# A centred query weight with a transposed input, and six units of the second expert weight converted inside the first expert steps

## The chip, the cores and the metric

The kernel runs on one core of one Trainium2 chip. The time is device microseconds of one launch; of several runs the median counts. Lower is better.

## The reference

One layer of cross attention and one mixture of experts, on 4 sequences of 512 tokens with 256 features, so N = 2048 tokens:

```python
x = x + xattn(layernorm(x), ctx, ctx, mask, ...)     # first half
x = x + ffn(layernorm(x), gate_w, w1, w2)            # second half
# xattn, 16 heads of 16: eps_ln = 1e-6, eps_k = 1e-6
qh = split(LN(q @ wq) * g + b); kh, vh likewise from ctx
q1 = relu(qh) + eps_k;  k1 = relu(kh) + eps_k
kv = k1^T v;  z = 1 / (q1 . sum(k1) + eps_k)
out = LN((q1 kv z) @ dense_w + dense_b) * g + b
# ffn: 8 experts, the two best of each token, softmax over the two
h = relu(x @ w1[e]^T);  y = h @ w2[e]^T;  out = sum of gate * y
```

The layer norm of the input has eps 1e-5 and no gain. It stands ahead of `q @ wq`, which is itself normalised with eps 1e-6: the query is normalised twice.

## The kernel before, in words

Everything lies in SBUF; the 2048 tokens are 16 tiles of 128. Each engine has its own program, and semaphores join them. There are five stretches.

**Pass 1** (`pass1`, `step1`) multiplies the context with the joined key and value weight, normalises, and builds the small key-value matrices of the four sequences (`kvbd`). Beside it the first expert weight (8 units, one for each expert, each 128 x 2048 f32) is loaded on ScalarE's queue, and the sums of squares of its units are taken (`sum_squares`, L676). VectorE also takes mean and variance of the input (L1055, L1061).

**Pass 2** (`pass23(..., step2, LAG2)`, 22 unrolled steps) makes the query and the attention. In step t each engine works on other tiles of the pipeline. VectorE normalises the input tile t (L1111), TensorE transposes it (L463), ScalarE copies it out (L746); TensorE multiplies tile t-1 with the query weight (L523); VectorE takes its statistics (L960, L962), ScalarE the root (L671), VectorE the reciprocal (L969) and `-mean*rs` (`shift`, L974), ScalarE normalises (L667); TensorE transposes (L463), ScalarE applies gain, bias and relu (L757), VectorE adds eps_k (L1095); TensorE multiplies with `kvbd` (L536), and VectorE divides (L1102, L1107, L1117). `keep_busy` (L475) issues three matmuls of 512 columns in each step whose result nobody reads.

In the same steps the first expert weight is converted: each unit becomes a scaled leading f16 part and an f16 rest. One step does half a unit (1024 of 2048 columns). The leading half 0 is made by ScalarE straight from the f32 (L691) and its rest by VectorE (`rest`, L993). For half 1 POOL first scales the raw half in place (L884), ScalarE casts it (L688), and POOL subtracts (L891). A unit's parts lie where the unit before it lay raw, so `leading` of unit k waits until both rests of unit k-1 are there (`wlo_done`). POOL also adds beta to the residual in each step (L877).

Between the passes ScalarE takes four sums of squares, and the attention rows are moved between partitions by DMA (`spread`).

**Pass 3** (`step3`, LAG3, 24 unrolled steps) does the dense layer, its norm, the residual, the second norm, the router's logits and the top two (L1160, L1175). In steps 9 to 20 it converts units 0 to 5 of the second expert weight, half a unit in each step: ScalarE L698, then one step later VectorE L1000 (`rest2`). SyncE's queue stores two row tiles in each step and in step 17 (NT + 1) issues the loads of units 6 and 7, 1 MB each, ahead of the later stores.

**Routing** is one chain on VectorE: positions of the tokens, then for each of the two choices `in_row` (L1253), `in_tile` (L1255) and `carry` (L1257), from which TensorE makes the slot table (L594). ScalarE takes the last two sums of squares, scales and casts units 6 and 7 (L821, L824), and POOL subtracts (L918). Then POOL gathers the rows of the first tiles (L928, L930).

**Expert steps** (`pass4`, `step4`, 39 steps of 128 slots, sorted by expert): in step j TensorE transposes the rows of tile j+2, and interleaves the second layer of tile j (L635, L636) with the first layer of tile j+1 (L624 to L626), eight blocks of each. The hidden values of tile j+1 come in two halves: ScalarE takes relu to f16 (L834), VectorE the rest (L1299); the second layer of the next step waits for each half (`hlo_done`). ScalarE and VectorE also scale the result (L843, L1309), VectorE copies the transposed rows (L1292), and POOL gathers and adds to the output (L930, L942). TensorE waits once, ahead of the first second layer, for all conversions (`wlo_done`, SPLIT + 2).

## Time and profile before

| | |
|---|---|
| median of 3 runs | 510.39 us (507.0 to 511.28) |
| profiled execution | 508.21 us, its span 506.4 us |
| busy in the span | PE 393.5, DVE 284.6, POOL 229.2, ACT 213.1 us |
| mean granted TensorE clock | 0.883 |
| pass 1 ends, pass 2 ends | about 66.5 us, 144.7 us |
| pass 3 ends | about 227.4 us |
| first expert matmul | 264.8 us |

The span is the time from the first to the last recorded instruction; 1.8 us of the execution lie outside it. A granted clock of 1.00 is 2.4 GHz and 0.50 is 1.2 GHz. Rows of the timeline give the start in us, the busy time, engine, line, operation and operands, `xN` where N instructions are merged, and in brackets how long the engine had been idle and who released it. A row of a window gives its bounds, its length, busy us and instructions of PE, PEld, DVE, ACT and POOL, then the granted clock, the DMA share and GB/s. A row of a group gives busy us and mean ns, then the idle time before it.

### The profile page before, as it was taken

Reading aid. Unit: us, or ns where it says so; the run is one execution under the profiler, and the core shown is the slowest. Engines: PE = TensorE matmul, PEld = TensorE weight load, DVE = VectorE, ACT = ScalarE, POOL = GpSimd, SP = SyncE. Lnnn points to the kernel's source line nnn. Section 1 sums busy time; section 2 is a strip of 40 time slices with the busy share of each in tenths; the row PEclk is TensorE's granted clock in tenths of the full one; section 3 lists DMA queues with packets and bytes.
Section 4 is the critical chain, followed back from the end, with each engine's and each line's share of the span. In section 5 each row is a group of like instructions: output and inputs, shape, how many; then the busy total and the mean of one; then the engine's idle time right before and its main releaser. Section 6 shows DMA issues by size and latency. Waiting matters only on the chain. (4 is left out here: it accounts for less than half of the span.)

```text
span 506.4 us, 11357 instructions
## 1 busy us (share of the span) xinstructions
PE 393.5 (78%) x3348; PEld 279.7 (55%) x3348; DVE 284.6 (56%) x826; ACT 213.1 (42%) x421; POOL 229.2 (45%) x281
## 2 busy tenths in 40 slices
PE   6776457765759787681129999999999999999980
PEld 2333234644535454441128777777777777777750
DVE  2899769899825589968963333433334333343330
ACT  0676635666764767646302223222232222322220
POOL 0454629576223436430722555455454555544421
PEclk9999758899878879955558999999999999999995
DMA  6888920011263111440001232322332223332221
GB/s 203 279 266 288 345 109 1 2 41 42 70 220 147 53 63 64 157 145 1 0 21 34 43 53 46 52 43 44 44 53 53 44 43 47 51 53 44 32 27 16
DMA packets 22609, 42.28 MB, mean 84 GB/s; under 512 B 3393, under 2 KB 17090, under 8 KB 21410
## 3 DMA queue, kind: packets, MB, share of 16 engines
q1 hardware_dynamic: 12770, 23.01, 13.6%
q0 software_dynamic: 7488, 10.23, 12.7%
q10 hardware_dynamic: 2304, 8.39, 5.2%
q8 instruction: 33, 0.54, 0.5%
q14 instruction: 14, 0.11, 0.1%
HBM read 29.95 MB, written 9.57 MB: 78 GB/s over the span
## 5 line engine op out<-in xcount | busy, mean ns | idle before, releaser
L1299 DVE SCALAR_TENSOR_TENSOR x_sb<-bank,x_sb 128x512 f16<-128x512 f32 x78 | 54.0, 692 | 143.6 <-ACT x_sb L834 143.6
L626 PE MATMUL bank<-x_sb,w_sb 128*128 128x128 f16 x624 | 124.2, 222 | 0.0
L624 PE MATMUL bank<-x_sb,w_sb 128*128 128x128 f16 x624 | 124.1, 222 | 0.0
L625 PE MATMUL bank<-x_sb,w_sb 128*128 128x128 f16 x624 | 123.6, 221 | 0.0
L834 ACT ACTIVATE x_sb<-bank 128x512 f16<-128x512 f32 x78 | 46.6, 597 | 180.4 <-PE bank L626 180.4
L635 PE MATMUL bank<-w_sb,x_sb 128*128 x312 | 118.8, 382 | 0.1
L942 POOL DMA_INDIRECT out<-x_sb,row_sb x39 | 62.1, 1593 | 59.6 <-DVE x_sb L1309 56.5
L636 PE MATMUL bank<-w_sb,x_sb 128*128 x312 | 85.0, 273 | 0.0
L624 PEld LDWEIGHTS bank<-x_sb,w_sb 128*128 x624 | 61.5, 99 | 41.2 <-issue 7.4
L625 PEld LDWEIGHTS bank<-x_sb,w_sb 128*128 x624 | 61.7, 99 | 3.1
L626 PEld LDWEIGHTS bank<-x_sb,w_sb 128*128 x624 | 61.4, 98 | 1.1
L930 POOL DMA_INDIRECT x_sb<-x_rows,grow_sb x39 | 39.5, 1013 | 29.8 <-POOL grow_sb L928 29.0
L475 PE MATMUL bank<-ident 128*128 128x512 f16 x126 | 42.8, 460 | 0.0
L486 PE MATMUL bank<-wkv_sb,x_sb 128*128 128x512 f32 x64 | 31.7, 629 | 4.8 <-DMA x_sb<-in_ctxT 4.8
L523 PE MATMUL bank<-wq_sb,work 128*128 128x256 f32 x64 | 21.5, 468 | 17.1 <-ACT work L667 16.1
L635 PEld LDWEIGHTS bank<-w_sb,x_sb 128*128 128x128 f16 x312 | 30.0, 96 | 4.6 <-issue 0.6
L463 PE MATMUL bank<-c_sb,work 128*128 128x128 f32 x96 | 22.1, 319 | 12.2 <-DVE work L1111 4.7
L928 POOL COPY grow_sb<-work 128x1 uint32 (+1 forms) x39 | 26.8, 687 | 9.1 <-DVE work L1275 5.8
L636 PEld LDWEIGHTS bank<-w_sb,x_sb 128*128 128x128 f16 x312 | 30.6, 98 | 0.1
L906 POOL TENSOR_TENSOR work<-work,gamma_sb 128x256 f32<-128x256 f32 x16 | 13.0, 811 | 35.9 <-ACT work L667 35.9
L891 POOL TENSOR_TENSOR w_sb<-w_sb 128x1024 f16<-128x1024 f32 x8 | 17.1, 2135 | 23.5 <-ACT w_sb L688 23.5
L857 POOL TENSOR_TENSOR work<-work,gamma_sb 128x256 f32<-128x256 f32 x16 | 11.9, 742 | 34.9 <-ACT work L667 34.8
(170 smaller groups left out, 746.5 us busy)
## 6 DMA issues: line engine op xcount, KB each, us to landing
w_sb<-in_w ACTq DMA_DIRECT2D x16, 512.0 KB, 5.1
w_sb<-in_w SPq DMA_DIRECT2D x8, 1024.0 KB, 6.9
x_sb<-in_ctxT SPq DMA_DIRECT2D x16, 128.0 KB, 4.1
w_sb<-in_xq SPq DMA_DIRECT2D x4, 512.0 KB, 6.1
x_sb<-in_xr SPq DMA_DIRECT2D x1, 2048.0 KB, 10.1
w_sb<-w_sb SPq DMA_DIRECT2D x16, 128.0 KB, 2.4
out<-wkv_sb SPq DMA_DIRECT2D x16, 128.0 KB, 1.7
x_rows<-vgb_sb SPq DMA_DIRECT2D x16, 128.0 KB, 1.8
```

Source lines behind the costliest of these rows:

```text
L475: nc.tensor.matmul(ps[:, :], ident16[:, :], ident16[:, :].unsqueeze(1).to_broadcast([P, 4, P]), start=True, stop=True)
L486: last = nc.tensor.matmul(kv_ps[u][:, :], ctx_sb[:, u, c, :], wkv_sb[:, c, :], start=(c == 0), stop=(c == DC - 1))
L624: nc.tensor.matmul(dst, w_hi, g_hi, start=(c == 0), stop=False)
L625: nc.tensor.matmul(dst, w_hi, g_lo, start=False, stop=False)
L626: last = nc.tensor.matmul(dst, w_lo, g_hi, start=False, stop=(c == DC - 1))
L635: nc.tensor.matmul(y_ps[par][:, :], h_hi, w[:, f * 2 * D:(f + 1) * 2 * D], start=(f == 0), stop=False)
L636: last = nc.tensor.matmul(y_ps[par][:, 0:D], h_lo, w[:, f * 2 * D:f * 2 * D + D], start=False, stop=(f == FC - 1))
L834: nc.scalar.activation(hT_sb[par][:, 0, half * 512:(half + 1) * 512], hT_ps[par][half][:, :], ACT.Relu).then_inc(hhi_done, 1)
L928: nc.gpsimd.tensor_copy(grow_sb[:, par], slot_row[:, col(j)]).then_inc(copied, 1)
L930: nc.gpsimd.indirect_dma_start(out=xg_sb[:, par], out_offset=None, in_=x2_rows, in_offset=bass.IndirectOffsetOnAxis(ap=grow_sb[:, par], ax ...
L942: nc.gpsimd.indirect_dma_start(out=out, out_offset=bass.IndirectOffsetOnAxis(ap=row_sb[:, par], axis=0), in_=y_sb[:, par], in_offset=None, ...
L1299: nc.vector.scalar_tensor_tensor(hT_sb[par][:, 1, a:b], hT_ps[par][half][:, :], 0.0, hT_sb[par][:, 0, a:b], ALU.max, ALU.subtract).then_in ...
```

## The change

Seven edits, in one kernel.

1. The query weight is centred once: its mean over the output features is taken off each row, and its mean over the input features off each column. That takes one reduce, one scaling and two subtractions on VectorE, two matmuls with a matrix of ones, and two more VectorE operations from PSUM, between pass 1 and pass 2.
2. With it the query needs neither the input's normalisation nor the mean of the second norm. The raw input comes transposed from the host (`xqT`, four loads of 512 KB into the place where the attention rows will lie), and `q_eps = (var + 1e-5) * 1e-6` stands in the root. Gone from each step of pass 2: L1111, the first pair of L463, L746, L974; L667 becomes a scaling.
3. eps_k is no longer added by VectorE (L1095 goes). TensorE adds `eps * kvbd` by one more matmul for each chunk, and ScalarE's relu writes the operand of the attention matmul directly.
4. In pass 2 both halves of each unit are made by ScalarE (L691's form) and VectorE (L993's form); POOL's L884 and L891 and ScalarE's L688 go.
5. In pass 3 only units 0 and 1 of the second weight are converted (steps 9 to 12). Units 2 to 7 are converted in the expert steps 0 to 5: after its other work of the step, ScalarE makes two leading halves and VectorE two rests. TensorE waits in steps 0 to 7 for the units that the step may use. Each expert gets at least one tile, so that tile j needs no expert above j. The first six expert steps are unrolled instead of two.
6. The sums of squares of units 6 and 7 write into the residual's place, and L821, L824 and L918 of the routing go.
7. TensorE gets 40 `keep_busy` matmuls ahead of the wait for the first choice's table, 20 ahead of the second, and 12 after the last.

```diff
+WARM = (40, 20, 12)
...
+        xT_sb = att_sb
...
-        SPLIT = 2 * (2 * E - 2)
+        EARLY = 2
...  pass4
-            for j in range(2):
-                step(j, j)
-            with eng.Fori(1, (ST - 5) // 2) as i:
+            for j in range(E - EARLY):
+                step(j, j % 2)
+            with eng.Fori((E - EARLY) // 2, (ST - 5) // 2) as i:
...  SyncE
+            for b in range(B):
+                sp.dma_start(xT_sb[:, b * TPB:(b + 1) * TPB], xqT[:, b * TPB:(b + 1) * TPB]).then_inc(xT_in[b], 16)
...
-                    sp.wait_ge(xTps_done, NT)
+                    sp.wait_ge(xmvcopy_done, B)
...  TensorE, ahead of pass 2
+            pe.wait_ge(wqrow_done, DC)
+            for c in range(DC):
+                last = nc.tensor.matmul(wqcol_ps[:, 0:D], const("ones"), wqr_sb[:, c, :], start=(c == 0), stop=(c == DC - 1))
+            last.then_inc(wqcol_done, 1)
...  TensorE, step2
-                    wait(pe, xT_done, s + 1)
+                    wait(pe, wqc_done, DC)
+                    wait(pe, xT_in[s // TPB], 16)
...
+                        nc.tensor.matmul(att_ps[:, c * KVW:(c + 1) * KVW], eps_sb[:, :], batch[:, c, :], start=True, stop=False)
                         last = nc.tensor.matmul(att_ps[:, c * KVW:(c + 1) * KVW], qpT_sb[:, us, c * P:(c + 1) * P],
-                                                batch[:, c, :], start=True, stop=True)
+                                                batch[:, c, :], start=False, stop=True)
...
-                if live(t, NT):
-                    wait(pe, xn_done, t + 1)
-                    wait(pe, xT_done, t)
-                    transpose(xT_ps, xn_sb[:, u], DC, xTps_done)
...  TensorE, routing and experts
+                    keep_busy(bank[2], WARM[k // NT])
...
+            keep_busy(bank[2], WARM[TOPK])
...
+                if j < E:
+                    pe.wait_ge(wlo_done, 2 * (E + max(j + 1, EARLY)))
...
-            pe.wait_ge(wlo_done, SPLIT + 2)
...  ScalarE, step2
-                    wait(act, xTps_done, s + 1)
-                    nc.scalar.copy(xT_sb[:, us], xT_ps[:, 0:D]).then_inc(xT_done, 1)
...
-                    wait(act, nmr_done["q"], s + 1)
-                    norm(qn_sb[:, us], q_ps[us][:, 0:D], rs["q"][:, us], nmr["q"][:, us], qn_done)
+                    wait(act, rs_done["q"], s + 1)
+                    nc.scalar.mul(qn_sb[:, us], q_ps[us][:, 0:D], rs["q"][:, us]).then_inc(qn_done, 1)
...
-                    leading((i - half) // 2, half, i, scaled=half == 1)
+                    leading((i - half) // 2, half, i)
...  ScalarE, step3, routing, step4
-                if live(i, 2 * E - 4):
+                if live(i, 2 * EARLY):
...
-            for i, k in enumerate((2 * E - 2, 2 * E - 1)):
-                nc.scalar.activation(unit(k), unit(k), ACT.Copy, scale=w_scale[:, k:k + 1]).then_inc(scaled_done, 1)
...
+                if isinstance(j, int) and j < E - EARLY:
+                    for half in range(2):
+                        leading2(E + EARLY + j, half, 2 * (E + EARLY + j) + half)
...  POOL
-                    nc.gpsimd.tensor_tensor(raw, raw, w_scale[:, col(i // 2)].to_broadcast([P, HALF]), ALU.mult).then_inc(scaled_done, 1)
...
-                    nc.gpsimd.tensor_tensor(lo[:, HALF:], unit(k)[:, HALF:], hi[:, HALF:], ALU.subtract).then_inc(wlo_done, 1)
...
-                nc.gpsimd.tensor_tensor(lo, raw2(k, 0, UNIT), hi, ALU.subtract).then_inc(wlo_done, 1)
...  VectorE, ahead of pass 2
+            nc.vector.tensor_reduce(wq_sum, wq_sb[:, :, :], AX.X, ALU.add).then_inc(wqsum_done, 1)
...
+            nc.vector.tensor_scalar(q_eps[:, :], x_mv[:, :, 1], EPS_IN, EPS_LN, ALU.add, ALU.mult).then_inc(qeps_done, 1)
...
+            nc.vector.tensor_scalar(wq_mean, wq_sum, 1.0 / D, None, ALU.mult).then_inc(wqmean_done, 1)
...
+                nc.vector.tensor_scalar(wqr_sb[:, c], wq_sb[:, c], wq_mean[:, c:c + 1], None, ALU.subtract).then_inc(wqrow_done, 1)
...
+                nc.vector.scalar_tensor_tensor(wq_sb[:, c], wqcol_ps[:, 0:D], -1.0 / D, wqr_sb[:, c],
+                                               ALU.mult, ALU.add).then_inc(wqc_done, 1)
...  VectorE, step2 (also gone: L1095 and shift)
-                    nc.vector.tensor_scalar(xn_sb[:, u], xq_sb[:, col(t)].rearrange("p a d -> p (a d)"), x_mv[:, col(t), 0],
-                                            x_rs[:, col(t)], ALU.subtract, ALU.mult).then_inc(xn_done, 1)
...
-                if half == 0 and live(i, 2 * E):
-                    rest((i - half) // 2, 0, HALF, i)
+                if live(i, 2 * E):
+                    rest((i - half) // 2, half * HALF, (half + 1) * HALF, i)
...  VectorE, step3, routing, step4
-                if live(i, 2 * E - 4):
+                if live(i, 2 * EARLY):
...
+            chain(ts(tiles_of[:, :], tiles_of[:, :], 1.0, None, ALU.max))
...
+                if isinstance(j, int) and j < E - EARLY:
+                    for half in range(2):
+                        rest2(E + EARLY + j, half * HALF, (half + 1) * HALF, 2 * (E + EARLY + j) + half)
```

## Rows read from the trace of the kernel before

**Rows 1.** Windows: pass 2, pass 3, routing, first expert layer, expert steps

```profile
66.50:144.70 78.20, 54.79 (x249) 38.73 (x250) 65.90 (x174) 50.15 (x102) 42.29 (x29) 0.85 0.17 49
144.70:227.40 82.70, 64.51 (x283) 39.27 (x281) 56.73 (x224) 53.19 (x120) 32.58 (x48) 0.81 0.32 109
227.40:264.00 36.60, 6.43 (x44) 4.79 (x42) 30.42 (x62) 13.38 (x11) 11.77 (x7) 0.50 0.03 8
264.00:270.00 6.00, 5.59 (x63) 5.47 (x63) 1.38 (x3) 1.19 (x2) 2.38 (x5) 0.63 0.16 46
270.00:495.00 225.00, 221.23 (x2589) 171.13 (x2586) 80.86 (x153) 59.75 (x116) 109.81 (x146) 1.00 0.28 44
```

**Rows 2.** Timeline, POOL and VectorE in pass 2

```profile
90.49 2.12 POOL L891 TENSOR_TENSOR w_sb<-w_sb 128x1024 f16<-128x1024 f32 x1 [2.85 <-ACT w_sb L688]
90.51 2.11 DVE L974 SCALAR_TENSOR_TENSOR nmr_q<-mv_q,rs_q 128x1 f32<-128x1 f32 x1
```

**Rows 3.** Routing: lines L1253 and L1255 (ns minimum/median/maximum), timeline of POOL and TensorE

```profile
L1253 DVE TENSOR_TENSOR x_sb<-work,c_sb x2: 2286/4216/6147, 237.3 to 242.5; 128x2048 f16<-128x2048 f32 x2
...
L1255 DVE TENSOR_TENSOR work<-work,c_sb x2: 807/2703/4599, 239.7 to 248.7; 128x624 f16<-128x624 f32 x2
...
241.48 5.05 POOL L918 TENSOR_TENSOR w_sb<-w_sb 128x2048 f16<-128x2048 f32 x1 [17.85 <-ACT w_sb L824]
...
242.67 1.75 PE L594 MATMUL bank<-work,x_sb 128*128 128x117 f16 x16 [8.94 <-DVE work L1257]
...
255.51 1.75 PE L594 MATMUL bank<-work,x_sb 128*128 128x117 f16 x16 [11.09 <-DVE work L1257]
```

**Rows 4.** Timeline, start of pass 2; DMA issues, the residual's load (us to landing)

```profile
66.52 0.24 DVE L1084 RECIPROCAL x_rs<-x_std 128x16 f32<-128x16 f32 x1
...
68.47 2.07 PE L523 MATMUL bank<-wq_sb,work 128*128 128x256 f32 x4 [0.46 <-ACT work L746]
...
x_sb<-in_xr SPq DMA_DIRECT2D x1, 2048.0 KB, 10.1
```

**Rows 5.** Timeline: VectorE in an expert step, and beside POOL's first gather

```profile
287.80 0.47 DVE L1309 SCALAR_TENSOR_TENSOR x_sb<-bank,work,x_sb 128x256 f32<-128x256 f32 x1
...
290.31 0.69 DVE L1299 SCALAR_TENSOR_TENSOR x_sb<-bank,x_sb 128x512 f16<-128x512 f32 x1 [1.70 <-ACT x_sb L834]
...
259.47 1.17 POOL L930 DMA_INDIRECT x_sb<-x_rows,grow_sb  x1 [0.88 <-POOL grow_sb L928]
...
260.45 0.20 DVE L1285 TENSOR_TENSOR work<-work 128x39 f32<-128x39 f32 x1
```

**Rows 6.** Timeline, VectorE in pass 2: steps 4 and 16

```profile
78.64 2.97 DVE L993 SCALAR_TENSOR_TENSOR w_sb<-w_sb,w_scale 128x1024 f16<-128x1024 f32 x1
...
129.31 0.17 DVE L1102 TENSOR_SCALAR z_sb<-bank 128x16 f32<-128x16 f32 x1
...
130.83 1.25 DVE L993 SCALAR_TENSOR_TENSOR w_sb<-w_sb,w_scale 128x1024 f16<-128x1024 f32 x1
```

**Rows 7.** Timeline, TensorE in pass 2, one step at full clock

```profile
88.40 1.10 PE L523 MATMUL bank<-wq_sb,work 128*128 128x256 f32 x4 [0.67 <-ACT work L667]
89.34 0.63 PE L536 MATMUL bank<-kvbd,work 128*128 128x136 f32 x4
...
90.02 0.81 PE L475 MATMUL bank<-ident 128*128 128x512 f16 x3
90.67 0.38 PE L463 MATMUL bank<-c_sb,work 128*128 128x128 f32 x2
```

**Rows 8.** Pass 3: timeline of VectorE and ScalarE, and the group of L698

```profile
198.72 1.50 DVE L1000 SCALAR_TENSOR_TENSOR w_sb<-w_sb,w_scale 128x1024 f16<-128x1024 f32 x1
...
206.82 1.50 DVE L1000 SCALAR_TENSOR_TENSOR w_sb<-w_sb,w_scale 128x1024 f16<-128x1024 f32 x1
...
219.06 0.41 ACT L790 CAST vgb_sb<-wkv_sb 128x256 f16<-128x256 f32 x1 [3.09 <-DMA x_rows<-vgb_sb]
...
L698 ACT ACTIVATE w_sb<-w_sb,w_scale 128x1024 f16<-128x1024 f32 x12 | 13.7, 1143 | 5.1 <-DVE w_sb L1000 5.1
```

More of the change, by code:

```diff
@@ L95, in constants, with build @@
     return c
-def build(nc, xq, xr, ctxT, maskT, wq, wkv, wd, gamma, beta, gbT, bd, gw, w1, w2, consts, out):
+def build(nc, xq, xqT, xr, ctxT, maskT, wq, wkv, wd, gamma, beta, gbT, bd, gw, w1, w2, consts, out):
     x2_rows = nc.dram_tensor("x2_rows", [N + P, 2 * D], F16).ap()
@@ L160, in build @@
         x_mv = sb("x_mv", [P, NT, 2])
-        x_std = sb("x_std", [P, NT])
-        x_rs = sb("x_rs", [P, NT])
+        q_eps = sb("q_eps", [P, NT])
+        eps_sb = sb("eps_sb", [P, P])
         def place(k):
@@ L171, in build @@
         att_sb = place(E + 4)
+        xT_sb = att_sb
         heads_sb = place(E + 6)
         work = sb("work", [P, 9, 2, D])
-        xn_sb, xT_sb, qn_sb, qr_sb, qpT_sb, head_sb, aT_sb, on_sb, x2T_sb = (work[:, i] for i in range(9))
+        qn_sb, qpT_sb, head_sb, aT_sb, on_sb, x2T_sb = (work[:, i] for i in (2, 4, 5, 6, 7, 8))
+        wq_sum, wq_mean, wqr_sb = work[:, 7, 0, 0:DC], work[:, 7, 0, DC:2 * DC], work[:, 8]
         squares = work[:, 0:4].rearrange("p i a d -> p (i a d)")
@@ L519, in step2 @@
                         pe.wait_ge(vn_done, NT)
-                    wait(pe, xT_done, s + 1)
+                    wait(pe, wqc_done, DC)
+                    wait(pe, xT_in[s // TPB], 16)
                     wait(pe, qn_done, s - 1)
                     for c in range(DC):
-                        last = nc.tensor.matmul(q_ps[us][:, 0:D], xT_sb[:, us, c * P:(c + 1) * P], wq_sb[:, c, :],
+                        last = nc.tensor.matmul(q_ps[us][:, 0:D], xT_sb[:, s, c * P:(c + 1) * P], wq_sb[:, c, :],
                                                 start=(c == 0), stop=(c == DC - 1))
@@ L531, in step2 @@
                     wait(pe, kvsum_done, (b + 1) * DC)
-                    wait(pe, qpT_done, s + 1)
+                    wait(pe, relu_q, (s + 1) * DC)
                     wait(pe, att_done, s)
@@ L680, in roots, with leading @@
                 nc.scalar.activation(w_root[:, a:b], total_sq[a, b][:, 0:b - a], ACT.Sqrt).then_inc(root_done, 1)
-            def leading(k, half, count, scaled=False):
+            def leading(k, half, count):
                 a, b = half * HALF, (half + 1) * HALF
-                if scaled:
-                    plain(act, (scaled_done, (count + 1) // 2))
-                    nc.scalar.copy(split(k)[0][:, a:b], unit(k)[:, a:b]).then_inc(whi_done, 1)
-                else:
-                    plain(act, (wlo_done, count - half))
-                    nc.scalar.activation(split(k)[0][:, a:b], unit(k)[:, a:b], ACT.Copy,
-                                         scale=w_scale[:, col(k)]).then_inc(whi_done, 1)
+                plain(act, (wlo_done, count - half))
+                nc.scalar.activation(split(k)[0][:, a:b], unit(k)[:, a:b], ACT.Copy,
+                                     scale=w_scale[:, col(k)]).then_inc(whi_done, 1)
             def leading2(k, half, count):
@@ L849, in _ @@
             nc.gpsimd.memset(zero_sb[:, :], 0.0).then_inc(zero_done, 1)
+            nc.gpsimd.memset(eps_sb[:, :], EPS_K).then_inc(eps_done, 1)
             pool.wait_ge(small_in, 16 * SMALL)
@@ L1081, in _ @@
             pass1(dve, step1)
-            dve.wait_ge(xstd_done, 1)
-            nc.vector.reciprocal(x_rs[:, :], x_std[:, :]).then_inc(xrs_done, 1)
-            dve.wait_ge(xrs_done, 1)
+            dve.wait_ge(late_in, 16 * LATE)
+            nc.vector.tensor_reduce(wq_sum, wq_sb[:, :, :], AX.X, ALU.add).then_inc(wqsum_done, 1)
+            dve.wait_ge(xmvcopy_done, B)
+            nc.vector.tensor_scalar(q_eps[:, :], x_mv[:, :, 1], EPS_IN, EPS_LN, ALU.add, ALU.mult).then_inc(qeps_done, 1)
+            dve.wait_ge(wqsum_done, 1)
+            nc.vector.tensor_scalar(wq_mean, wq_sum, 1.0 / D, None, ALU.mult).then_inc(wqmean_done, 1)
+            dve.wait_ge(wqmean_done, 1)
+            for c in range(DC):
+                nc.vector.tensor_scalar(wqr_sb[:, c], wq_sb[:, c], wq_mean[:, c:c + 1], None, ALU.subtract).then_inc(wqrow_done, 1)
+            dve.wait_ge(wqrow_done, DC)
+            dve.wait_ge(wqcol_done, 1)
+            for c in range(DC):
+                nc.vector.scalar_tensor_tensor(wq_sb[:, c], wqcol_ps[:, 0:D], -1.0 / D, wqr_sb[:, c],
+                                               ALU.mult, ALU.add).then_inc(wqc_done, 1)
             def step2(t, u):
@@ L1090, in step2 @@
                     inverse("q", r, ur, qn_done)
-                s, us = t - 5, (u - 5) % 2
-                if live(s, NT):
-                    wait(dve, relu_q, (s + 1) * DC)
-                    nc.vector.tensor_scalar(qpT_sb[:, us], qr_sb[:, us], EPS_K, None, ALU.add).then_inc(qpT_done, 1)
                 s, us = t - 6, u
@@ L1128, in step2 @@
                 i, half = t - CONV2 - 1, (u - CONV2 - 1) % 2
-                if half == 0 and live(i, 2 * E):
-                    rest((i - half) // 2, 0, HALF, i)
+                if live(i, 2 * E):
+                    rest((i - half) // 2, half * HALF, (half + 1) * HALF, i)
             pass23(dve, step2, LAG2)
```

57 lines of the change are left out of this document (19 added, 38 removed).

## The prediction

> **What bounds the kernel now.** I read the windows by stage first, then the timeline of each stage for who waits for whom, then single lines whose shortest and longest durations differ. The windows [rows 1] show four different limits. In the 225 us of expert steps TensorE is busy 221 at full clock: only its own work counts there, and ScalarE and VectorE are idle for 4.2 and 3.7 us of each of the 39 steps ((225 - 59.75) / 39 and (225 - 80.86) / 39). In pass 2 VectorE is busy 65.9 of 78.2 us while TensorE has gaps. In pass 3 VectorE (56.7) and TensorE (64.5 of 82.7) share the bound. In the routing VectorE is busy 30.4 of 36.6 us and TensorE runs at 1.2 GHz with almost nothing to do.
>
> The busy time of VectorE is partly no work. `-mean*rs`, one element in each partition, takes 2.11 us where it starts 0.02 us after a POOL subtraction of 2.12 us, and ends with it [rows 2]. In the routing `in_row` (L1253) takes 2.29 us for one choice and 6.15 for the other, and `in_tile` (L1255) 0.81 and 4.60 [rows 3]; the long ones stand beside POOL's L918, of which the first starts at 241.48. So POOL's f32 tensor work stops VectorE for its whole duration. The change takes the weight work off POOL in both places.
>
> **Start of pass 2: costs 3.0 us.** Before, VectorE starts the last preparation at 66.52 and the first query matmul at 68.47 [rows 4]. Now the chain from 66.52 is: a reduce of 512 elements (0.7, an estimate by the 0.69 of the 512-element operation in [rows 5]), the scaling 0.25, two subtractions of 256 elements (0.7 with hand-over), two f32 matmuls of 256 columns at 1.2 GHz (2.07 for the pair [rows 4]), and two operations from PSUM at 0.47 each [rows 5], 4.7 to 4.9 us with the waits. The first query matmul comes at about 71.4 instead of 68.47. Bounds 2 and 4. The four new loads hide behind pass 1: they are issued with the late weights, over 20 us ahead of their use. They move 2 MB, as much as the residual's load, which landed after 10.1 us [rows 4]; if that cover failed, half of this, 5 us, would show. I take 0. The memset on POOL and the maximum in the routing add 0.4.
>
> **Pass 2: gains 9.5 us.** The rests of steps 4 and 16 start at 78.64 and 130.83: 52.2 us for 12 steps, 4.35 each [rows 6]. VectorE's unblocked work of a new step is the stretch from L1102 to the rest, 1.52, plus the rest 1.25, plus at most 0.2 for the reciprocal: 2.8 to 2.9 us [rows 6] (`-mean*rs` leaves this stretch, the wait for z takes its place). TensorE at full clock now needs 2.27 from L523 to the next L463 pair [rows 7] (query, attention, one pair, three keep_busy; the pair that goes is the one that starts at 90.67), plus the eps matmuls at 0.46 (as L536 from 89.34 on, at most its 0.63): 2.7 to 2.9. ScalarE was busy 50.15 us for 22 steps, 2.3 each [rows 1], and loses a copy. One hand-over stays: every second step ScalarE's leading half waits for the rest that VectorE does last in its step, and then scales the next query tile 1.1 us late (1143 ns, [rows 8]); TensorE's query and attention matmuls (1.6 to 2.1) follow, so VectorE meets z some 0.8 late in every second step. That gives 3.2 on average; 2.9 is the lower bound and 4.35 (nothing gained) the upper. The late steps have less work: from the rest of step 16 at 130.83 to the end at 144.7 are 13.9 us for five and a half steps [rows 1, 6], 2.5 each. The new kernel needs from its first rest 15 x 3.2 (rests of steps 4 to 19) + 1.3 + 5.2 for steps 20 and 21 = 54.5, against 66.1 from 78.64 to 144.7. That is 11.6; I take 2 off for the first steps at 1.2 GHz, where TensorE alone needs twice 2.75. Gain 9.5, bounds 0 and 14. The squares between the passes are no new wait: ScalarE can start them at the last rest, and the moving of the last rows, which ends later, stays as long as it was.
>
> **Pass 3: gains 4.0 us.** The steps with conversion take 4.05 us (198.72 and 206.82 are two steps apart [rows 8]). Steps 9 to 12 keep it. In the others 1.25 to 1.50 of VectorE goes and 1.14 of ScalarE; 2.7 is left on VectorE, and TensorE's own work is 64.5 / 24 = 2.7 [rows 1], so I take 3.0. Steps 14 to 17 gain 1.05 each. Then comes a wait which doesn't go: ScalarE stands 3.09 us at 219.06 for a store of rows [rows 8] that lies in the queue behind the 2 MB of units 6 and 7, issued in step 17. That load moves earlier only by what steps 14 to 16 gained; what step 18 could save is waited there. After it the steps are TensorE's, at 1.2 GHz. Bounds 1.5 and 8.
>
> **Routing: gains 6.7 us, and 0.5 behind it.** The blocked time is (6.15 - 2.29) + (4.60 - 0.81) = 7.65 us, on the path [rows 3]. Against it stand the keep_busy matmuls. TensorE is idle from 242.67 - 8.94 = 233.73. A keep_busy matmul takes 0.217 at full clock (0.65 for three from 90.02 to 90.67 [rows 7]), 0.43 at half. How long the clock takes to rise: in the 6 us from 264 the mean was 0.63, which is 0.37 x 6 / 0.5 = 4.4 us at half [rows 1]. So 40 take about 4 + 31 x 0.217 = 10.7 us, to 244.5, 1.6 late. Then 16 slot matmuls at full clock, 0.9, and 20 keep_busy, 4.3: 249.7. VectorE has the second table 12.84 - 7.65 = 5.2 us after the first, at 248.1. TensorE ends the slots at about 250.6 instead of 257.26. The twelve later ones, 2.6 us, lie beside POOL's first gather, which starts after that. The first expert layer then runs at full clock at least in part: it needs about 2.6 instead of 4.4 us, but the rows of tile 2, transposed next, were gathered only 0.6 us before they were used, so I give 0.5. Bounds: 7.7, and 0 where the clock stays low (below).
>
> **Expert steps: costs 1.0 us.** Each of six steps gets two leading halves (2.3 on ScalarE, idle 4.2) and two rests (2.5 on VectorE, idle 3.7). Where in the step: VectorE falls idle at 290.31 - 1.70 = 288.61, its next work, the rest of the first hidden half, starts at 290.31 after 1.70 idle [rows 5]. 2.5 us of rests push that by 0.8 to 0.9. Its 0.69 then ends at 291.9, and TensorE takes that half up at the next step's start, about 1.1 us after the old end of 291.0 (the step is 225 / 39 = 5.8 us long, and the first hidden half is made in its middle); the slack is used to within 0.3. The conversion itself is used two steps later. I give 0.2 a step. Bounds 0 and 10.
>
> One rule speaks against this edit. Beside POOL's gather (259.47, 1.17 us) a VectorE operation with both inputs in SBUF started at 260.45 and took its usual 0.20 [rows 5], so I take such work as unhindered. The Trainium skill, "SBUF — State Buffer", section "Who interferes with whom", says that a VectorE instruction with two SBUF inputs and a POOL instruction that reads SBUF exclude each other for the whole instruction. The stops of [rows 2, 3] agree with that rule; the row at 260.45 doesn't show it for a gather.
>
> **Sum.** 508.2 (the profiled execution: span 506.4 and 1.8 around it) + 3.0 + 0.4 - 9.5 - 4.0 - 6.7 - 0.5 + 1.0 = 491.9. The profiled run lies 2.2 below the median of 510.39, inside the spread of 507.0 to 511.28. I predict 492.
>
> **The rivals.**
> *A: pass 2 gains nothing.* The two-sided wait between ScalarE's leading half and VectorE's rest, each late by the other, or TensorE at 1.2 GHz (5.5 us a step) for the first six or so steps, takes the 9.5 back. For it: VectorE gets eight more rests, and TensorE more work. Against: pass 3 has the same hand-over with 4.05 us and more VectorE work. 501.5.
> *B: the clock doesn't rise for the 40.* Then they take 17.2 us to 250.9, the slots 1.75, the 20 another 8.6, the slots 1.75: 263.0 instead of 257.26, 5.7 lost in place of 6.7 won: 504. Against: a busy TensorE got its full clock in 4.4 us at 264.
> *C: POOL and the new rests exclude each other in the expert steps.* POOL is busy 2.8 us a step (109.81 / 39 [rows 1]); if the rests wait for all of it, less some 1.2 of slack, six steps lose 1.6 each, 10 us in all: 501. The rule of the Trainium skill named above ("SBUF — State Buffer", "Who interferes with whom") would have it so.
> *D, slower than before: conversions stop TensorE.* If ScalarE's and VectorE's conversion lies ahead of the hidden halves in full, 2.3 + 2.5 and 2.8 of POOL's blocking, less the 1.7 of idle time, are 5.9 us a step, 35 in six, and TensorE's clock falls in the gaps: 526. It decides from 3 us a step, where the 17 gained are gone. Against: the engines' idle time in a step is larger than their new work.
>
> **Chances.** My forecast (486 to 498) 0.62; A 0.13; B 0.06; C 0.09; A with C, about 511, 0.05; D 0.05. The range leaves out D and A with C and the ends beyond the bounds: 484 to 504. A measurement of this kernel tells 1% (5 us) from no change. Faster by over 1% (below 505.3) holds the forecast, A, B and C: 0.88. Within 1%: 0.07. Slower: 0.05.
>
> **What would show it.** The rests of pass 2 start 3.2 us apart, none of VectorE's small operations over 0.5 us; the first query matmul at about 71.4; L1000's steps behind step 13 at 3.0 us; L1253 and L1255 twice at 2.29 and 0.81; granted clock 1.00 from about 238 us of the old scale on; 5.8 us between the result scalings in expert steps 1 to 6 as in the later ones. It is wrong if the rests of pass 2 stand 4 us apart, or if TensorE waits for `hlo_done` in the first steps.

## The result, and the profile after

The changed kernel takes **484.51 us** (median of 4 runs, 483.44 to 486.32), the kernel before 510.64 in the same session (4 runs): ratio 0.9506, 95% interval 0.9453 to 0.9559. The profiled execution took 486.32 us, its span 484.5 at a mean granted clock of 0.916; before they were 508.21, 506.4 and 0.883. So the change is worth 21.9 us by the traces; 16.3 were forecast.

Windows of the changed kernel over the same stages as [rows 1], with the busy time of PE, PEld, DVE, ACT and POOL, the granted clock, the DMA share and GB/s:

```profile
66.10:133.10 67.00, 54.18 (x287) 40.68 (x287) 47.19 (x140) 44.50 (x86) 11.00 (x16) 0.88 0.25 80
133.10:212.70 79.60, 61.11 (x281) 37.99 (x279) 46.20 (x216) 45.50 (x112) 28.47 (x48) 0.83 0.34 113
212.70:241.60 28.90, 22.05 (x116) 10.77 (x114) 22.83 (x63) 5.57 (x7) 2.54 (x4) 0.83 0.03 9
248.00:472.00 224.00, 221.51 (x2587) 170.95 (x2584) 95.03 (x165) 72.08 (x127) 113.38 (x145) 1.00 0.28 45
```

Pass 2 shrank from 78 to 67 us and the routing from 37 to 29; pass 3 lost 3, and the expert steps stayed as long, though VectorE and ScalarE do 14 and 12 us more in them. VectorE's own timeline shows how it got there: pass 2 at its steady pace, the two tables of the routing, and a rest of the hidden units in an expert step.

```profile
113.25 1.25 DVE L977 SCALAR_TENSOR_TENSOR w_sb<-w_sb,w_scale 128x1024 f16<-128x1024 f32 x1
114.42 0.16 DVE L953 RECIPROCAL rs_q<-std_q 128x1 f32<-128x1 f32 x1
115.57 0.17 DVE L1093 TENSOR_SCALAR z_sb<-bank 128x16 f32<-128x16 f32 x1 [0.99 <-PE bank L551]
...
222.93 2.28 DVE L1239 TENSOR_TENSOR x_sb<-work,c_sb 128x2048 f16<-128x2048 f32 x1
225.25 0.81 DVE L1241 TENSOR_TENSOR work<-work,c_sb 128x624 f16<-128x624 f32 x1
...
228.12 2.28 DVE L1239 TENSOR_TENSOR x_sb<-work,c_sb 128x2048 f16<-128x2048 f32 x1
230.44 0.81 DVE L1241 TENSOR_TENSOR work<-work,c_sb 128x624 f16<-128x624 f32 x1
...
259.21 0.69 DVE L1285 SCALAR_TENSOR_TENSOR x_sb<-bank,x_sb 128x512 f16<-128x512 f32 x1 [1.29 <-ACT x_sb L833]
259.82 0.48 DVE L1298 SCALAR_TENSOR_TENSOR x_sb<-bank,work,x_sb 128x256 f32<-128x256 f32 x1
260.21 0.41 DVE L1278 COPY x_sb<-bank 128x512 f16<-128x512 f16 x1
260.62 2.48 DVE L984 SCALAR_TENSOR_TENSOR w_sb<-w_sb,w_scale 128x1024 f16<-128x1024 f32 x2
263.02 0.68 DVE L1285 SCALAR_TENSOR_TENSOR x_sb<-bank,x_sb 128x512 f16<-128x512 f32 x1
265.14 0.69 DVE L1285 SCALAR_TENSOR_TENSOR x_sb<-bank,x_sb 128x512 f16<-128x512 f32 x1 [1.44 <-ACT x_sb L833]
```

No small operation takes 2 us any more (against [rows 2]), both tables take 2.28 and 0.81 (against [rows 3]), and the two rests of an expert step (L984, 2.48 for both) fill the idle time that stood ahead of the first hidden half in [rows 5]: that wait is gone, the step is 5.9 us long (259.21 to 265.14), 0.1 more than before.

Not everything went well in pass 3. These are two waits of ScalarE and TensorE behind its step 17:

```profile
204.06 0.40 ACT L795 CAST vgb_sb<-wkv_sb 128x256 f16<-128x256 f32 x1 [6.07 <-DMA x_rows<-vgb_sb]
...
204.88 0.66 PE L470 MATMUL bank<-c_sb,wkv_sb 128*128 128x128 f32 x2 [4.22 <-ACT work L798]
```

In [rows 8] the same wait was 3.09 us. It doubled, because the steps ahead of it became shorter and the loads of units 6 and 7 did not. The run `early6` below, which has the conversions in these steps again, shows it:

```profile
205.77 0.40 ACT L795 CAST vgb_sb<-wkv_sb 128x256 f16<-128x256 f32 x1 [3.48 <-DMA x_rows<-vgb_sb]
```

### The profile page after: what moved, and what is told of

Same layout as the page of the kernel before. It is cut to its first block and busy times, and to the rows that moved or that the text cites. A ratio compares the mean times of both kernels' runs of the same rounds, so it can differ in the third digit from the quotient of the medians.

```text
span 484.5 us, 11445 instructions
## 1 busy us (share of the span) xinstructions
PE 406.4 (84%) x3456; PEld 286.7 (59%) x3456; DVE 260.1 (54%) x797; ACT 204.2 (42%) x404; POOL 186.5 (38%) x264
## 5 line engine op out<-in xcount | busy, mean ns | idle before, releaser
L926 POOL DMA_INDIRECT out<-x_sb,row_sb x39 | 65.3, 1674 | 60.8 <-DVE x_sb L1298 59.3
L482 PE MATMUL bank<-ident 128*128 128x512 f16 x198 | 57.2, 421 | 0.0
L482 PEld LDWEIGHTS bank<-ident 128*128 128x128 f16 x198 | 19.9, 110 | 18.7 <-issue 5.6
L890 POOL COPY work<-w_sb 128x256 f32<-128x256 f32 x16 | 6.3, 398 | 61.1 <-DMA w_sb<-w_sb 59.4
L505 PE MATMUL bank<-work 128*128 128x130 f32 x64 | 12.0, 314 | 17.5 <-DVE work L1042 11.2
L537 PE MATMUL bank<-wq_sb,w_sb 128*128 128x256 f32 x64 | 20.4, 452 | 7.2 <-ACT work L755 6.2
L505 PEld LDWEIGHTS bank<-work 128*128 128x128 f32 x64 | 9.7, 211 | 27.8 <-issue 19.4
## 6 DMA issues: line engine op xcount, KB each, us to landing
x_sb<-in_xr SPq DMA_DIRECT2D x1, 2048.0 KB, 13.4
```

The lines of the kernel that those rows point to most:

```text
L482: nc.tensor.matmul(ps[:, :], ident16[:, :], ident16[:, :].unsqueeze(1).to_broadcast([P, 4, P]), start=True, stop=True)
L926: nc.gpsimd.indirect_dma_start(out=out, out_offset=bass.IndirectOffsetOnAxis(ap=row_sb[:, par], axis=0), in_=y_sb[:, par], in_offset=None, ...
```

## The experiments

Twelve kernels. "Last attention operation", "last maximum" (VectorE's MAX8 that ends pass 3) and "slot rows" (the routing's result) are places in each trace, by which stages are compared.

**conv_only: the kernel before with the conversions of pass 2 alone.** The unit's second half goes from GpSimd to the two others, nothing else.

```diff
-                    leading((i - half) // 2, half, i, scaled=half == 1)
+                    leading((i - half) // 2, half, i)
...  POOL: both tensor_tensor of the second half gone
-                if half == 0 and live(i, 2 * E):
-                    rest((i - half) // 2, 0, HALF, i)
+                if live(i, 2 * E):
+                    rest((i - half) // 2, half * HALF, (half + 1) * HALF, i)
```

> The kernel before with one edit: in pass 2 both halves of each unit of the first expert weight are made by ScalarE and VectorE, and POOL keeps only its beta additions. Query chain, pass 3, routing and expert steps as before. Theory (POOL's weight work stops VectorE, and that is most of pass 2's gain): VectorE then has some 3.3 us of work a step plus hand-over, so the rests stand 3.6 to 3.9 us apart instead of 4.35 for two steps' worth of one rest each; pass 2 gets 6 to 10 us shorter, about 502 us. Rival (the gain comes from taking the query's operations off VectorE, and eight more rests eat what POOL's silence gives): 4.2 us or more a step, no gain, 508 to 511 us.

504.43 us (502.56 to 506.38), ratio 0.9897 (0.9843 to 0.9951). The rests stood 3.22 us apart, closer than the 3.6 to 3.9 expected here, but pass 2 began 11 us late. VectorE's timeline at the end of pass 1, and GpSimd's:

```profile
65.49 0.29 DVE L1061 TENSOR_TENSOR kvg_sb<-kvacc_sb,vgb_sb 128x128 f32<-128x128 f32 x1 [0.75 <-ACT kvacc_sb L728]
65.70 11.24 DVE L1062 TENSOR_SCALAR kvbd<-c_sb,kvacc_sb 128x8 f32<-128x8 f32 x1
76.86 0.34 DVE L1065 SCALAR_TENSOR_TENSOR kvbd<-vgb_sb,kvacc_sb,kvg_sb 128x128 f32<-128x128 f32 x1
...
66.00 10.91 POOL L877 TENSOR_TENSOR x_sb<-x_sb,beta_sb 128x256 f32<-128x256 f32 x16
```

An operation on eight columns took 11.24 us. It began 0.30 us before GpSimd started its 16 additions of beta to the residual, and ended with the last of them. In the kernel before, GpSimd could make only three of them there, because it then waited for the weights' scale. Without that wait they form one train. (In the kernel before, the same operation took 2.41 us beside its three.)

**conv_hold: the same with the additions held**, one to a step.

```diff
+                    wait(pool, q_done, t + 1)
                     nc.gpsimd.tensor_tensor(row, row, beta_sb[:, :], ALU.add).then_inc(xb_done, 1)
```

> The kernel of the run before with pass 2's conversions shared out between ScalarE and VectorE alone (504.43 us), and GpSimd's 16 additions of beta are no longer made in one train once the residual's load has landed: each waits for the query projection of its own step, so one of 0.69 us falls in each 3.2 us step. Theory (the train of 11 us holds up VectorE's kvbd operation, 11.24 us instead of 0.36, and with it everything behind): the kvbd operation is back at 0.36 us, pass 1 ends at 66 to 67 us, and the time falls by 10.5 to 11.5 us, to 493 to 494. Rival 1 (the kvbd operation waits for something else that happens to end with the train): it stays at over 10 us, 504 us. Rival 2 (an addition in each step holds up a rest in each step by up to 0.69 us): pass 1 ends at 66, but the rests are 3.5 to 3.9 us apart instead of 3.22, and the time is 498 to 504.

495.94 us (495.27 to 497.65), ratio 0.9733 (0.9703 to 0.9764), 8.5 less than conv_only; 10.5 to 11.5 were expected. The kvbd operation is back at 0.36, the last one of pass 1 starts at 66.45 instead of 77.46: the 11.0 us were the train's. But 3.0 come back, since the rests stand 3.42 us apart: VectorE was full in these steps (busy 38.7 of the 40 us from 85 us on), and an operation beside an addition took longer (this one 0.27 in conv_only).

```profile
108.41 0.75 DVE L1082 TENSOR_SCALAR work<-work 128x256 f32<-128x256 f32 x1
...
108.18 0.83 POOL L878 TENSOR_TENSOR x_sb<-x_sb,beta_sb 128x256 f32<-128x256 f32 x1 [2.71 <-PE bank L523]
```

So rival 2 is partly right too, with 0.2 us a step.

**query_only: the changed kernel with GpSimd's share of pass 2 put back.**

```diff
+                        plain(act, (scaled_done, (i + 1) // 2))
+                        nc.scalar.copy(split(k)[0][:, HALF:], unit(k)[:, HALF:]).then_inc(whi_done, 1)
...  POOL: both tensor_tensor of the second half back; VectorE: rest for half 0 only
```

> The changed kernel with one edit undone: in pass 2 POOL again scales and subtracts half 1 of each unit and ScalarE casts it, as before the change. Theory (POOL stops VectorE): VectorE has few operations left that read two SBUF operands, yet the rest of half 0 is one, so it is hit once in two steps; 3.4 to 3.8 us a step instead of 3.19, 4 to 9 us slower than the changed kernel, 489 to 494 us. Rival (the query chain was all): the same time as the changed kernel, 484 to 486 us.

487.41 us (485.11 to 488.30), ratio 0.9553 (0.9505 to 0.9602). From the last kvbd operation to the last attention operation it is 67.2 us, against 66.7 in the changed kernel, 66.8 in conv_hold and 77.9 before. **In pass 2, each of the two cures alone wins nearly all that both win.** (The stretch of the changed kernel holds some 1.2 us of its own train of additions; in `hold`, below, which holds them back as conv_hold does, it is 64.9, and in `late67` 66.2. So both cures together are 0.6 to 1.9 us better than conv_hold.) The time fell between the two expectations, 489 to 494 and 484 to 486. GpSimd still stops VectorE, but VectorE now has the room for it:

```profile
89.49 2.34 DVE L996 SCALAR_TENSOR_TENSOR w_sb<-w_sb,w_scale 128x1024 f16<-128x1024 f32 x1 [2.43 <-ACT w_sb L701]
91.75 0.15 DVE L972 RECIPROCAL rs_q<-std_q 128x1 f32<-128x1 f32 x1
93.19 0.17 DVE L1112 TENSOR_SCALAR z_sb<-bank 128x16 f32<-128x16 f32 x1 [1.29 <-PE bank L551]
```

The rest takes 2.34 instead of 1.25 us, and right behind it VectorE waits 1.29 us for TensorE anyway.

**early6: units 0 to 5 converted in pass 3**, none of units 2 to 5 in the expert steps.

```diff
-        EARLY = 2
+        EARLY = 6
```

> The changed kernel with EARLY = 6: units 0 to 5 of the second weight are converted in pass 3 as before the change, units 6 and 7 in expert steps 0 and 1. Theory (pass 3 gains 3 us by the deferral, and the six deferred units cost the expert steps at most 0.4): 2.5 to 4 us slower than the changed kernel, 487 to 489 us, with the routing unchanged. Rival (the deferral gains nothing because the wait for the stores behind the loads takes it back): 484 to 485 us.

488.87 us (487.60 to 490.59), ratio 0.9607 (0.9563 to 0.9651). Pass 3 (last attention operation to last maximum) takes 81.8 us, 2.4 more than the 79.5 of the changed kernel. So moving four units is worth 2.4 us in the traces, and 3.2 to 4.4 by the medians (485.68 and 484.51 us for the changed kernel in two sessions). The steps without conversion win more than that, but the wait for the store takes a part back: it is 6.07 instead of 3.48 us.

**early0: no unit converted in pass 3**, all eight in the first eight expert steps, each in the very step for which TensorE waits for it.

```diff
-        EARLY = 2
+        EARLY = 0
```

> The changed kernel with EARLY = 0: all eight units of the second weight are converted in the expert steps, each in the step that needs it, so TensorE waits for the whole conversion. It shows the price of the prediction's rival D. Theory: each of eight steps stands some 5 us (relu, result scaling, two leading halves, two rests), 40 us in all, less 3 to 4 gained in pass 3, with a clock that may fall in the gaps: 515 to 530 us. Rival (the conversions overlap the second layer's wait): under 500 us.

533.32 us (one run). Pass 3 is shorter (73.3 us instead of 79.5), but the steps of the first eight tiles take 12 us instead of 5.8. 515 to 530 were expected. The waits of TensorE from 240 to 330 us, in total, times and longest:

```profile
PE bank L648 <- DVE w_sb L984: 23.5, 5, 4.7
PE bank L648 <- issue: 8.7, 2, 4.6
```

```profile
284.00:330.00 46.00, 31.64 (x272) 23.55 (x272) 14.41 (x19) 11.49 (x16) 12.46 (x16) 0.75 0.15 24
```

The 46 us of the window hold PE work of 31.6 and a granted clock of 0.75: besides the stop of 4.1 to 4.7 us in each step, the clock falls in it, and the next step starts at 1.2 GHz. This is rival D, and at about the price the prediction gave it, some 6 us a step, though it is made up otherwise: the stop and the clock, without the 2.8 us of GpSimd's blocking; the changed kernel moves six of these eight units and pays 0.4 us, since each is ready two steps ahead of its use.

**warm0: none of the 72 keep_busy matmuls.**

```diff
-WARM = (40, 20, 12)
+WARM = (0, 0, 0)
```

> The changed kernel without its 72 keep_busy matmuls in the routing (WARM = 0, 0, 0). Theory (the 40 end later than the first table and win nothing, and the clock has fallen again 0.6 us into the first expert layer): slots end within 0.3 us of the 235.4 of the changed kernel, the first expert layer takes 4.4 instead of 4.5 us: 484 to 485 us, no change. Rival (they keep the clock up for the first expert steps and for the slots): 1.5 to 3 us slower than the changed kernel.

487.71 us (485.14 to 489.27), ratio 0.9583 (0.9538 to 0.9629). From the first table to the slot rows it is 13.14 us with them and 13.14 without. VectorE makes the tables, and 16 slot matmuls fit beside them at 1.03 us with the 72 or at 1.75 without. From the slot rows to the first hidden half it is 9.93 with and 10.19 without. So they are worth 0.3 us at most in the trace; by the medians the kernel without them is 2 to 3 us slower, which its profiled execution (485.14) doesn't show. The median lies where the rival of the expectation put it, but `actq` below, whose trace shows no gain or loss, has a median as high (488.08). This isn't settled.

**pool_tt and pool_memset: GpSimd work beside the tables of the routing.**

```diff
+            pool.wait_ge(scale_done, 3)
+            for i in range(2):
+                nc.gpsimd.tensor_tensor(scratch[:, i * UNIT:(i + 1) * UNIT], unit(2 * E - 2), unit(2 * E - 1), ALU.subtract).then_inc(wait_pool, 1)
...  pool_memset: six memsets of 4096 f16 in their place
+                nc.gpsimd.memset(scratch[:, 0:2 * UNIT], 0.0).then_inc(wait_pool, 1)
```

> The changed kernel with POOL work put back into the routing: two subtractions of 2048 f32 columns into unused room, from the point where the last scales are ready; nobody uses or waits for the result but POOL itself, ahead of its gathers. Theory (a POOL operation that reads SBUF stops VectorE operations with two SBUF inputs for its whole duration): in_row and in_tile take up to 6 and 5 us instead of 2.28 and 0.81 us, the slot table comes 6 to 9 us later, about 492 us. Rival (what stopped VectorE before was something else, such as the ScalarE casts beside it): durations unchanged, 484 to 486 us.

504.77 us (one run), 20 more. Half of it lies in the routing: 33.7 us from the last maximum to the slot rows instead of 24.0. The two subtractions run from 230.44 for 11.50 us:

```profile
230.27 2.28 DVE L1245 TENSOR_TENSOR x_sb<-work,c_sb 128x2048 f16<-128x2048 f32 x1
232.59 5.00 DVE L1247 TENSOR_TENSOR work<-work,c_sb 128x624 f16<-128x624 f32 x1
237.62 6.28 DVE L1249 TENSOR_TENSOR work<-work 128x1872 f16<-128x1872 f16 x1
...
230.44 11.50 POOL L908 TENSOR_TENSOR w_sb<-w_sb 128x2048 f16<-128x2048 f32 x2 [13.95 <-DVE w_scale L977]
```

The operation under way goes on (2.28). The first subtraction takes 6.48 us of the 11.50 and ends at 236.92, the second at 241.94. Each of VectorE's next two operations is over only 0.7 and 2.0 us behind such an end (237.59 and 243.90), which is about its own undisturbed time (0.81 and 2.11): it waited for the subtraction and then ran. The other half was no part of the test. The kvbd operation of this execution took 11.25 us, and the train of additions started 0.30 us after it, as in conv_only. The routing's edit can't reach back to pass 1; so the changed kernel carries this risk itself. It came in one of the eight traces that have this train, and in none of the ten timed runs of the changed kernel (488.86 at most).

> The changed kernel with six memsets of 4096 f16 columns on POOL at the same place, 9 us or more in all, which write SBUF and read nothing. The Trainium skill, "SBUF — State Buffer", section "Who interferes with whom", says that a VectorE instruction with two SBUF inputs contends only with a POOL instruction that reads SBUF. By that in_row and in_tile keep 2.28 and 0.81 us, and the time stays at 484 to 487 us unless the memsets end after the slot table. Rival (any POOL operation stops VectorE): as with the subtractions, 490 us or more.

498.89 us (one run), where the rule named in the expectation gave 484 to 487 if the memsets ended in time. They took 21.4 us, though, and the slot rows came 32.7 us after the last maximum instead of 24.0. The tables took their 2.28 and 0.81 beside the memsets, but later, smaller operations did not:

```profile
228.12 0.81 DVE L1249 TENSOR_TENSOR work<-work,c_sb 128x624 f16<-128x624 f32 x1
...
233.31 0.81 DVE L1249 TENSOR_TENSOR work<-work,c_sb 128x624 f16<-128x624 f32 x1
...
237.33 2.88 DVE L1258 TENSOR_SCALAR work<-work 128x39 f32<-128x39 f32 x1
240.24 3.58 DVE L1261 TENSOR_SCALAR work<-work 128x7 f32<-128x7 f32 x6
...
244.08 3.25 DVE L1264 CAST work<-work 128x7 int32<-128x7 f32 x1
...
225.95 21.36 POOL L910 MEMSET w_sb<- 128x4096 f16 x6 [14.93 <-DVE w_scale L979]
```

What a GpSimd operation stops depends on both sides. One that reads (pool_tt) stops VectorE's two-input operations. One that only writes leaves those alone and stops `tensor_scalar` and casts from SBUF to SBUF. The Trainium skill, "SBUF — State Buffer", "Who interferes with whom", says the first of a GpSimd instruction that reads against one that only writes, and of `copy`, `cast` and `tensor_scalar` that they can enter a mode in which they contend with GpSimd; the rows agree. So neither side of the expectation holds for the time: the two-input operations were spared, and the kernel was slower all the same.

**actq: the loads of units 6 and 7 from ScalarE's queue** instead of SyncE's.

```diff
-                    for e in (6, 7):
-                        sp.dma_start(unit(E + e), w2[:, e]).then_inc(w2_in[e], 16)
+                    for e in (6, 7):
+                        act.dma_start(unit(E + e), w2[:, e]).then_inc(w2_in[e], 16)
```

> The changed kernel with the loads of units 6 and 7 of the second weight issued by ScalarE in step 17 of pass 3 instead of SyncE, so that the row stores no longer stand behind them in one queue. Theory (ScalarE's wait of 4 to 5 us near 200 us is the queue's order): that wait shrinks to under 1.5 us, and TensorE keeps its clock through the last steps: 3 to 6 us faster than the changed kernel, 479 to 482 us. Rival (the loads fill the DMA engines themselves, whatever the queue): the wait stays, 484 to 486 us.

488.08 us (486.11 to 489.63), ratio 0.9588 (0.9535 to 0.9641). The stall is unchanged:

```profile
205.31 0.40 ACT L790 CAST vgb_sb<-wkv_sb 128x256 f16<-128x256 f32 x1 [6.23 <-DMA x_rows<-vgb_sb]
...
206.13 0.66 PE L465 MATMUL bank<-c_sb,wkv_sb 128*128 128x128 f32 x2 [4.22 <-ACT work L793]
```

So it isn't the order in one queue that holds the store up. That it shares the DMA engines with the loads fits their share, 94% busy from 195 to 200 us in the changed kernel (the last windows of this section), and `late67`, which takes the loads away.

**again, hold and late67, in one session.** `again` is the changed kernel itself. `hold` adds conv_hold's wait to it. `late67` is `hold` with the loads of units 6 and 7 behind the last store of pass 3, their squares written to a free unit's place, and their sum and scale placed later in the routing.

```diff
-                if isinstance(t, int) and t == NT + 1:
-                    sp.wait_ge(head_done, NT)
-                    for e in (6, 7):
-                        sp.dma_start(unit(E + e), w2[:, e]).then_inc(w2_in[e], 16)
             pass23(sp, step, LAG3)
+            sp.wait_ge(head_done, NT)
+            for e in (6, 7):
+                sp.dma_start(unit(E + e), w2[:, e]).then_inc(w2_in[e], 16)
```

> The changed kernel itself once more, on the chip of this call, to compare the others with: 483 to 488 us. Its profile shows by how much the place of the residual's landing (67.3 us in the profile at hand) varies: if it lands more than 2 us earlier, the train of additions starts beside the kvbd operation and the run is 11 us longer.

> The changed kernel with each of GpSimd's 16 additions of beta held until the query projection of its own step. In the changed kernel's profile the train of additions started at 67.29 us, after the last kvbd operation, and touched only a subtraction (1.14 us for two instead of 0.62) and the scale's four small operations (1.35 instead of 0.71). Theory: nothing to win but some 0.5 to 1 us before the first rest, against at most 0.2 us a step lost: 483 to 486 us, the same as the unchanged one in this call within 0.3%. Rival (an addition a step slows the rests): rests 3.4 us or more apart instead of 3.19, 487 us or more.

> The kernel with the held additions, and the loads of the raw units 6 and 7 of the second layer (1 MB each, queued at 194.9 us in pass 3) are queued behind the last store of pass 3; their squares go to a free slot of the weight buffer, their matmul stands between the two halves of the slot matmuls and their scale behind both halves on VectorE. Theory (the stall of 4.2 to 5.1 us on ScalarE, TensorE and VectorE at 200 to 206 us is the stores waiting behind 2 MB of loads on the DMA engines): the stall goes, pass 3 ends 3 to 4.5 us earlier, VectorE's four scale operations (0.7 us) move and cost the same: 3 to 4.5 us less than the kernel with held additions, 480 to 482 us. Rival (the stall is something else, the stores' own latency): pass 3 as long as before, 484 us. Rival 2 (the loads now delay the stores of the last steps' rows or the gather): pass 3 shorter by 4 us, routing longer by as much, 484 us.

`again` 485.68 us (484.37 to 488.86, 6 runs), `hold` 484.74 (482.60 to 485.98, 5 runs), `late67` **478.19** (477.49 to 481.23, 5 runs, ratio to the kernel before 0.9413, interval 0.9381 to 0.9444). In the trace of `again` the train started at 65.50, 1.8 us earlier than in the first one and 0.75 behind the start of the kvbd operation that it met in conv_only, which took its 0.36 here. `hold` is no slower and perhaps 0.9 faster, which isn't clear of the spread: its rests stand 3.18 us apart, as before, since its VectorE has room (busy 31.5 of 40 us). `late67` wins 6.6 over it, more than the 3 to 4.5 expected. Pass 3 is 70.6 us long instead of 77.9 in `hold`. Its longest wait for a store there:

```profile
199.33 0.40 ACT L794 CAST vgb_sb<-wkv_sb 128x256 f16<-128x256 f32 x1 [1.21 <-DMA x_rows<-vgb_sb]
```

Its windows over the end of pass 3, and then those of the changed kernel:

```profile
200.00:205.00 5.00, 3.76 (x24) 2.21 (x25) 2.84 (x17) 2.24 (x5) 1.16 (x2) 1.00 0.63 202
205.00:210.00 5.00, 5.00 (x26) 2.44 (x26) 4.01 (x15) 2.05 (x3) 0.00 (x0) 1.00 0.66 274
```

```profile
195.00:200.00 5.00, 3.50 (x23) 2.40 (x24) 4.02 (x24) 2.13 (x7) 1.64 (x3) 1.00 0.94 325
200.00:205.00 5.00, 0.78 (x4) 0.24 (x3) 0.00 (x0) 0.94 (x4) 0.46 (x1) 0.72 0.76 247
205.00:210.00 5.00, 3.85 (x16) 2.73 (x17) 1.92 (x10) 1.54 (x5) 1.55 (x3) 0.50 0.24 79
```

While the changed kernel waits, TensorE does 0.78 us of work in 5, and then the granted clock is 0.50 until the 40 keep_busy matmuls of the routing. In `late67` it stays at 1.00. So the stall cost about 7 us in all: the step that holds it takes 7.69 us in `hold` and 2.54 in `late67` (from one maximum to the next), and the last three steps, at a granted clock of 0.62 to 0.70 in `hold`, 5.56 and 3.86.

## Why the prediction was right, and where its sizes were off

The predicted time, 492, lies 7.5 us above the measured one, which falls out of the forecast's 486 to 498 and only just into the range of 484 to 504. Every sign was right; the terms, by the places in the two traces:

- **Start of pass 2, +3.0.** The first query matmul came at 71.28 (forecast 71.4). From the last kvbd operation to the first rest it is 14.66 us instead of 12.38, so +2.3; pass 1 itself ended 0.4 earlier. Its cover of the loads held, and the residual's load, now behind them, landed after 13.4 us instead of 10.1. This delay is why the train of additions missed the kvbd operation in this execution. The prediction said nothing of GpSimd's additions: it took POOL's weight work away and did not ask what POOL would then do at once. It cost some 1.2 us here (two subtractions 1.14 us instead of 0.62 in `hold`, the four operations of the scale 1.35 instead of 0.71), about half of the 2.3, and 11 us in conv_only and in the execution of pool_tt. So only some 1.1 of the 2.3 is the centring's.
- **Pass 2, -9.5.** The pace is 3.19 us a step (80.50 to 128.32 in 15), as forecast with 3.2, with the wait for z in every second step (0.99 us at 115.57, forecast 0.8). The gain summed from it was too small. From the first rest to the end it is 52.6 us instead of the 54.5 worked out: the tail took 4.8 and not 6.5. And the 2 us taken off for first steps at 1.2 GHz was wrong: the clock was at 1.00 again about 2 us after the first rest (80.50, 83.71, 87.70: no slow step). Up to the last attention operation the trace gained 11.6, forecast 6.1 (9.5 - 3.0 - 0.4): this is 5.5 of the miss of 5.6 in the traces. The reason was half right: GpSimd's stops were real, but query_only shows that taking them away is worth 0.5 us in pass 2 once VectorE is relieved of the normalisation, and conv_hold that the reverse nearly holds as well (66.8, against 64.9 and 66.2 in the two runs that have both cures and the additions held back). The forecast treated them as one term and so didn't see that either would do.
- **Pass 3, -4.0.** Measured -3.1, near the forecast in part by luck, since two errors cancel. The five steps behind the last conversion took 2.2 to 2.9 us each instead of 3.8 to 4.3 and won 6.5 us, where four steps of 1.05 were forecast. The step with the stall gave 3.9 of it back (7.42 us instead of 3.56): the wait for the store "which doesn't go" grew from 3.09 to 6.07 us. Its whole price with the clock is 7 (late67). The wait was named, its growth and what it does to the clock were not.
- **Routing, -6.7, and -0.5 behind it.** Measured -7.5 from the last maximum to the slot rows; from the first table on 20.81 us became 13.14, which is the blocked time of 7.65 in full. The forecast held 1 us back because it took TensorE for the last to be ready. The 40 keep_busy took 10.75 us (forecast 10.7), but nothing hung on them: warm0 has the same 13.14 us. Behind the slot rows 0.2 instead of 0.5 came: the clock fell again 0.6 us into the first expert layer, after an idle time of 3.1 us for the first gather.

```profile
218.66 10.75 PE L482 MATMUL bank<-ident 128*128 128x512 f16 x40
...
241.17 0.40 PE L470 MATMUL bank<-ident,x_sb 128*128 128x128 f16 x4 [3.13 <-DMA x_sb<-x_rows,grow_sb]
...
243.03 0.23 PE L639 MATMUL bank<-x_sb,w_sb 128*128 128x128 f16 x1
243.16 0.29 PE L637 MATMUL bank<-x_sb,w_sb 128*128 128x128 f16 x1
243.23 0.31 PE L638 MATMUL bank<-x_sb,w_sb 128*128 128x128 f16 x1
```

- **Expert steps, +1.0.** Measured +0.4 (first hidden half to the end: 238.1 before, 238.5 after).

The rivals: *A* (nothing in pass 2) and *B* (the clock stays low for the 40) are excluded by the rows above. *C* didn't come, as far as VectorE is concerned: the 16 rests of the second weight took 1.25 to 1.50 us, though GpSimd was busy 2.8 us a step.

```profile
L984 DVE SCALAR_TENSOR_TENSOR w_sb<-w_sb,w_scale x16: 1252/1282/1503, 170.8 to 279.6; 128x1024 f16<-128x1024 f32 x16
...
261.13 2.25 POOL L926 DMA_INDIRECT out<-x_sb,row_sb  x1 [0.97 <-DVE x_sb L1298]
...
290.54 1.60 POOL L926 DMA_INDIRECT out<-x_sb,row_sb  x1 [1.67 <-DVE x_sb L1298]
```

In the expert steps two of them take 2.48 us, as long as undisturbed; the 1.50 is in pass 3. Most of GpSimd's time in these steps is the issue of gathers (1.0 us) and scatters (1.6). It was GpSimd that waited: the five scatters that it issues beside a pair of rests take 2.21 to 2.25 us, all later ones 1.56 to 1.60. In each of the five the rests had started first (260.62, the scatter 261.13), and nothing hung on the 0.6 us. No trace has a scatter that starts ahead of a rest. The row on which the prediction leant is weak support: the VectorE operation at 260.45 overlapped the gather only in its last 0.2 us. But one pair of rests (248.97) started 0.4 us after a gather (248.56, 0.98 us) and took its 2.48 us. The rule of the Trainium skill ("SBUF — State Buffer", "Who interferes with whom"), by which the one that starts first keeps the other waiting, agrees with pool_tt for tensor operations and with the scatters; this gather, which kept nobody waiting, doesn't show it. *D* is real as a mechanism (early0: 47 us longer by the traces), and stayed away since the units are ready two steps early.

## What to carry to other kernels

When work is taken off an engine, follow what that engine does next: here GpSimd ran into 16 additions that used to be spread out, and one small VectorE operation could be held up for 11 us by them, or not, by a few tenths of a microsecond in when they start. Two cures for one bottleneck needn't add up: put each back alone before crediting it. And a wait of TensorE costs more than itself, because the clock can fall behind it: moving a bulk load of 2 MB from beside the stores on which it waits was worth 6.6 us, a quarter of what the whole change won.

## What the runs showed of the hardware

- A VectorE operation can be held up by a whole train of GpSimd operations, not only by one: 11.24 and 11.25 us for the train of 16 (conv_only, pool_tt), 2.41 before for a train of three. It was so when the train started 0.30 us after it. Where the train started 0.34 us after it (early0) it took its usual 0.36, and the second operation of this kind, where it met the train (early0 and three other traces), 0.68 to 0.79 instead of 0.22, longer by less than one addition. Why it isn't let in between in the first case is open.
- Which operation is held up depends on its kind and GpSimd's (pool_tt and pool_memset, above).
- It goes the other way too: GpSimd's issue of a scatter took 2.21 to 2.25 us where two VectorE rests had started just before it, and 1.56 to 1.60 in the later steps (the changed kernel).
- Loads and a store from different queues delayed the store as much as those of one queue did: a wait of 6.23 us (actq) and of 6.07.
